# Zero-padded query tiles and score products over 128 rows in an eight-core transformer block

## The chip, the cores and the metric

The kernel runs on the eight cores of one Trainium2 chip. Each core works alone on one batch row; nothing is exchanged. The metric is the device time of one execution on the slowest core, in microseconds. On each core TensorE multiplies matrices, VectorE (DVE) and ScalarE (ACT) read its results out of PSUM and prepare its operands, GpSimd (POOL) builds constants and does work between SBUF tiles, and SyncE (SP) issues nearly all DMAs. The engines run their own instruction streams and wait for each other by semaphores.

## The reference

A vision-transformer block on 513 tokens of width 256 (16 heads of 16), cut to what matters:

```python
h = einsum('bhid,oi,od->bho', x, weighted_sum, weight)      # tokenizer, x is (8, 512, 256, 4)
h = concatenate([cls_tok, h], axis=1)
# attention, causal mask, on the layer norm of h
Q, K, V = heads(z @ WQ), heads(z @ WK), heads(z @ WV)
score = softmax(Q @ K.T / sqrt(16) + mask)
h = h + (score @ V) @ WO
# mixture of experts, top 2 of 8 by a router's softmax, on the layer norm of h
t = einsum('bsh,ehr->bser', z, w1) * mw[..., None]
h = h + gelu(einsum('bser,erf->bsf', t, w2)) @ lin2_w + lin2_b
```

## The kernel before

Operands of most products are split into a high part and a rest (names ending in _hi and _lo), and three products of the parts replace one of full precision. ScalarE writes the high part and VectorE (for some weights GpSimd) the rest.

**Order.** There is no planner. `STREAMS` names some twenty streams of steps by a letter, and the string `WEAVE` is their order, written out by hand: each letter takes the next step of its stream. Every engine walks the same `SCHEDULE` and issues, for each step, its own part of it. So the string sets the order on all engines and on SP's queue at once, and an instruction that waits holds everything behind it on its engine.

**Opening.** Eight x tiles (x 0 to 7) land by DMA. For each, ScalarE makes x_hi and VectorE x_lo (step `rest`, L1100). The steps `tok` multiply them with the tokenizer's weights into two PSUM banks, one for each pair of token tiles (streams k and K); a step is six products of 256 columns. When a pair is complete, `h` copies it out and takes the variance, `z` normalises, `zt` transposes by TensorE (L419) and splits, and `qk` multiplies with the query and key weights. The first half of the tokens is pair 0, the second half pair 1.

**Stacks.** Two heads share a slot of the tiles qs and ks: partitions 0 to 63 hold the even head, 64 to 127 the odd one, each with its high and low parts stacked along the contraction, and two rows (48 and 49 of the 64) that hold the maximum later. The step `stack` writes four slots at a time: four products over 64 rows each for k and for q (L485), then VectorE writes ks (L1138) and ScalarE qs (L913).

**Scores.** The first pass (step `max`, stream m, 22 units) writes the causal mask into PSUM by a product of 128 rows (L554), adds the score products over 64 rows (L558), the even head on the upper half of the array and the odd one on the lower half, and VectorE reduces the unit to its maxima (L1174). After the maxima of eight heads and half of the tokens, `shift` combines them with the class token's scores (cs), `shifted` transposes them, and SP writes them into two rows of each head's queries (L743). The second pass (step `exp`, streams A and B, 24 units) repeats the score products transposed (L577); ScalarE writes their exponentials to one of seven tiles pt (L958); GpSimd clears what lies above the diagonal (L841); `pv` multiplies with the values in four column strips of 32 (L596). Both passes and the stacks take turns in two PSUM double banks, the ring `scores`: a unit's products wait until the unit two before it has been read out.

**After attention.** `att` and `wo` project (L529), the second norm, the router and the experts follow, and the feed-forward products (`mid`, `lin`, through L412) fill the last third.

Of the kernel before, what the change touches and what calls it, by code (L numbers as in the profile page):

```python
# [4 lines left out]


# [1 line left out]

# [5 lines left out]
ACT = mybir.ActivationFunctionType  # L14
AX_X = mybir.AxisListType.X
F32 = mybir.dt.float32
F32R = mybir.dt.float32r
# [3 lines left out]
P = 128  # L21
B, S, IN, DD = 8, 512, 256, 4
# [7 lines left out]
HALF = S // 2  # L30
# [12 lines left out]
ROWS = 64  # L43
PAIRS = HH // 2
ROW_M = 3 * DK
# [1 line left out]
BLOCKS = {Q_HIGH: (0, 1), Q_LOW: (2,), K_HIGH: (0, 2), K_LOW: (1,)}  # L47
QK_ORDER = (0, 2, 1, 3)
SLOTS = NH // 2
PT_SLOTS = 7  # L50
G_SLOTS = 3
LIN_LAG = 2

# [1 line left out]
def rows_of(e):  # L55

    return slice(ROWS * e, ROWS * (e + 1))
# [67 lines left out]
    "f": [("seed", 0)] + FFN_A[:-1] + FFN_B[:1] + FFN_A[-1:] + [("store", 0), ("seed", 1)] + FFN_B[1:] + [("store", 1)],  # L125
}
WEAVE = """
gggwgwgoxo kxkKwxrrKr xkxkKKruKk ohkxkwxkul hrxKoKKrrr lzzuzzjzjj hjzluujjcq
qjjmlmhmql mvqhcmsmmv mmAAlDAsmc mmmahmmamA macAAaamaA saAaamaamh amcBaaaBaa
amBaabBlmm amhcahBBbm bbbBBbsbaa bbbbaBlbBa aBBlaBlBhb bbbBBbbbaa fabbbbbabb  # L130
bbMfbMbfMM bMfbfMfbMb Mbfffffbff fbbfffffff ffffffffff fffff
"""


# [75 lines left out]
def build(nc, xT, cls_tok, wrow, wsT, wqk, wv, wo, rw, rb, w1, w2, lw, lb, out):  # L210
    ctx = ExitStack()
    with ctx:
        def sb(name, shape, dt=F32):
            return ctx.enter_context(nc.sbuf_tensor(name, shape, dt))

        def sem(name):
            return ctx.enter_context(nc.semaphore(name))
# [52 lines left out]
        z = sb("z", [P, NT + 1, D])  # L270
        stats, mv = sb("stats", [P, NT + 1, 6]), sb("mv", [P, NT + 1, 2])
        veps, rstd = sb("veps", [P, NT + 1]), sb("rstd", [P, NT + 1])
        qs, ks = sb("qs", [P, SLOTS, S], F32R), sb("ks", [P, SLOTS, S], F32R)
        va = sb("va", [P, NT, NH, 2 * DK])
        kc = sb("kc", [P, HT])
        kblk_hi, kblk_lo = sb("kblk_hi", [P, HT, NH], F32R), sb("kblk_lo", [P, HT, NH], F32R)
# [25 lines left out]
            sem(n) for n in ("tok_w", "cls_in", "wqk_loaded", "wv_loaded", "w1_loaded", "small_in", "w2_in", "lw_in"))  # L302

        wrow_in, row_full, ones_set, warm_set = sem("wrow_in"), sem("row_full"), sem("ones_set"), sem("warm_set")
        x_in = [sem(f"x_in{i}") for i in range(KX // 2 + 1)]
        consts, dve_step = sem("consts"), sem("dve_step")
        identb_ready, va_set, vcls_set = (sem(n) for n in ("identb_ready", "va_set", "vcls_set"))
# [71 lines left out]
        def half_tiles(p):  # L379
            return (2 * p, 2 * p + 1)  # L380
# [25 lines left out]
        def _(pe):  # L406
            T = nc.tensor
# [134 lines left out]
            def max_unit(qt, s0, w):  # L542
                n = P * (qt + 1)
                for s in range(s0, s0 + w):
                    i = 2 * (s // PAIRS) + s % 2
                    scores.taken(pe, ("stack_q", i))
                    scores.taken(pe, ("stack_k", i))
                if (qt, s0) == (0, 0):
                    pe.wait_ge(identb_ready, 1)
                    pe.wait_ge(consts, 12)  # L550
                ps, full = scores.use(pe, ("max", qt, s0, w))

                for e in range(2):
                    T.matmul(ps[:, e, 0:w * n].rearrange("p (h n) -> p h n", h=w)[:, :, n - P:n], identb[:, :],  # L554
                             maskq[:, :].rearrange("p (a n) -> p a n", a=1).broadcast_to([P, w, P]), start=True, stop=False, skip_group_check=True)
                for i in range(w):
                    for e in range(2):
                        ins = T.matmul(ps[:, e, i * n:(i + 1) * n], qs[rows_of(e), s0 + i, qt * P:(qt + 1) * P], ks[rows_of(e), s0 + i, 0:n],  # L558
                                       start=False, stop=True, skip_group_check=True)
                ins.then_inc(full, 1)  # L560

# [6 lines left out]
            def exp_unit(p, g, kt):  # L568
                hh = 4 * g // HH
                if (g % 2, kt) == (0, 0):  # L570
                    pe.wait_ge(shift_in[p][hh], 2 * 16)
                ps, full = scores.use(pe, ("exp", p, g, kt))
                q0 = max(HALF * p, kt * P)
                n = HALF * (p + 1) - q0
                for i in range(2):
                    for e in range(2):
                        ins = T.matmul(ps[:, e, i * n:(i + 1) * n], ks[rows_of(e), 2 * g + i, kt * P:(kt + 1) * P], qs[rows_of(e), 2 * g + i, q0:q0 + n],  # L577
                                       start=(i == 0), stop=True, skip_group_check=True)
                ins.then_inc(full, 1)

# [135 lines left out]
        def _(sp):  # L716
# [22 lines left out]
            def shifted(p, hh):  # L739

                general.taken(sp, ("shift", p, hh))
                for e in range(2):
                    sp.dma_start(qs[ROWS * e + ROW_M:ROWS * e + ROW_M + 2, PAIRS * hh:PAIRS * (hh + 1), HALF * p:HALF * (p + 1)].bitcast(F32),  # L743
                                 mT[HH * e:HH * (e + 1), p, hh, :]).then_inc(shift_in[p][hh], 16)

            def store(p):
# [12 lines left out]
        def _(pool):  # L759
# [35 lines left out]
            def consts_step():  # L795
# [13 lines left out]
                G.memset(va[:, :, :, DK:DK + 1], 1.0).then_inc(va_set, 1)  # L809
                G.memset(va[:, :, :, DK + 1:2 * DK], 0.0).then_inc(va_set, 1)  # L810
                G.memset(vcls[:, :, DK:DK + 1], 1.0).then_inc(vcls_set, 1)

            def cls1():
                norm(variances("cls1"), CLS, 1)
# [45 lines left out]
        def _(act):  # L860
# [49 lines left out]

            def stack(i):
                ps, free = scores.written(act, ("stack_q", i))
                A.activation(qs[:, PAIRS * (i // 2) + i % 2:PAIRS * (i // 2) + PAIRS:2, :], ps[:, :, :], ACT.Copy).then_inc(free, 1)  # L913

            def qk(j, half):
                ps, _ = qk_ring(j).written(act, ("qk", j, half))
# [121 lines left out]
        def _(dve):  # L1038
# [136 lines left out]

            def shift(p, hh):

                for qt in half_tiles(p):
                    for u in max_units(qt, hh)[-2:]:
                        scores.taken(dve, u)  # L1180
# [139 lines left out]
```

## Time and profile before

| | us |
|---|---|
| median of 3 runs | 157.91 (157.17 to 159.81) |
| the profiled execution, its own time | 157.43 |
| its span on the slowest core | 155.6 |
| spans of the eight cores | 152.3 to 155.6 |
| TensorE busy | 136.1 (87%) |
| VectorE busy | 93.0 (60%) |
| ScalarE busy | 75.4 (48%) |
| GpSimd busy | 41.9 (27%) |

The span runs from the first to the last instruction of the program; an execution's time has a little more around it. A matmul's row starts when it is issued to the array and lasts until its last result has left it, so consecutive ones overlap; how fast products follow each other is read from their starts. The letters L and a number are a line of the kernel; line 412 is a helper through which most split products go.

### The profile page before, as it was taken

What the parts mean: (1) busy time and instruction counts of PE and PEld (TensorE: products, weight loads), DVE (VectorE), ACT (ScalarE), POOL (GpSimd) and SP (SyncE); (2) the same over time, 40 slices, a digit from 0 to 9 for tenths busy, and PEclk for the clock granted to TensorE, in tenths of its full rate; (3) what the DMA queues carried; (4) which work ended last, traced back from release to release, by engine and by line L of the source; (5) the groups of instructions that cost most, each with busy time, mean ns of one, the idle gap of its engine ahead of it and who ended that gap; (6) DMA issues with size and microseconds to landing.
All of it is one profiled execution on the core that took longest, in us unless ns stands there. A gap on an engine that the chain in (4) does not pass through costs nothing.

```text
span 155.6 us, 2829 instructions; the slowest of 8 cores (152.3 to 155.6 us)
## 1 busy us (share of the span) xinstructions
PE 136.1 (87%) x1073; PEld 107.0 (69%) x1073; DVE 93.0 (60%) x210; ACT 75.4 (48%) x141; POOL 41.9 (27%) x61
## 2 busy tenths in 40 slices
PE   7789397598788987888999999999999999899992
PEld 3489296597455764355556646676899799799991
DVE  4865744565668394998789848465466546322220
ACT  2860902253442618328576867876415126253342
POOL 6402001110005173645408182892020060000000
PEclk9999969789999999999999999999999999999999
DMA  5899300799000000000000000000000000020001
GB/s 87 251 299 312 99 4 0 179 267 353 11 4 0 0 4 0 6 4 0 4 4 2 0 8 0 0 6 0 0 0 4 0 0 0 4 68 0 0 6 67
DMA packets 4768, 8.00 MB, mean 51 GB/s; under 512 B 721, under 2 KB 2961, under 8 KB 4754
## 3 DMA queue, kind: packets, MB, share of 16 engines
q1 hardware_dynamic: 4752, 7.81, 17.3%
q8 instruction: 9, 0.15, 0.4%
q14 instruction: 5, 0.04, 0.1%
q10 hardware_dynamic: 2, 0.00, 0.0%
HBM read 7.22 MB, written 0.53 MB: 50 GB/s over the span
## 4 chain that ended last, share of the span: by engine, by line
PE 64%; DVE 15%; DMA 7%; ACT 5%; issue 4%; SPq 2%; POOL 0%; ACTq 0%; DVEq 0%
PE bank L412 30%; DVE top L1174 9%; PE double L412 9%; DMA wqk_in<-in_wqk 7%; PE double L577 5%; PE bank L596 4%; PE bank L419 4%; PE bank L529 3%; PE double L558 3%; ACT pt L958 3%; PE double L485 2%; PE double L554 2%; DVE tT_lo L1049 1%; DVE ks L1138 1%; SPq L721 1%
## 5 line engine op out<-in xcount | busy, mean ns | idle before, releaser
L1174 DVE TENSOR_REDUCE top<-double 128x2 f32<-128x768 f32 (+3 forms) x22 | 23.8, 1123 | 4.5 <-PE double L558 4.4
L958 ACT ACTIVATE pt<-double 128x1024 f32<-128x1024 f32 (+1 forms) x24 | 20.3, 883 | 9.9 <-PE double L577 9.8
L1275 DVE TENSOR_TENSOR g_lo<-g,g_hi 128x258 fp32r<-128x258 f32 (+1 forms) x16 | 6.7, 424 | 15.9 <-ACT g_hi L1020 14.5
L412 PE MATMUL bank<-tT_hi,w_hi 128*128 128x258 f32 (+1 forms) x48 | 14.3, 298 | 0.4 <-DVE raw_b L1268 0.3
L773 POOL TENSOR_TENSOR rstd<-veps,minus_half 128x2 f32<-128x2 f32 (+1 forms) x6 | 4.4, 734 | 37.9 <-DVE veps L1059 37.9
L412 PE MATMUL bank<-wtok_hi,x_hi 128*128 128x256 f32 x32 | 10.7, 334 | 4.3 <-DVE x_lo L1100 4.3
L841 POOL TENSOR_SCALAR_AFFINE_SELECT pt<-pt 128x512 f32<-128x512 f32 x16 | 10.1, 647 | 15.2 <-ACT pt L958 15.2
L412 PE MATMUL bank<-tT_lo,w_hi 128*128 128x258 f32 (+1 forms) x48 | 13.6, 283 | 0.0
L412 PE MATMUL bank<-tT_hi,w_lo 128*128 128x258 f32 (+1 forms) x48 | 13.5, 282 | 0.0
L793 POOL TENSOR_TENSOR w_lo<-w_raw,w_hi 128x512 fp32r<-128x512 f32 x8 | 10.1, 1274 | 7.8 <-ACT w_hi L875 7.2
L577 PE MATMUL double<-qs,ks 64*128 64x256 f32 (+1 forms) x96 | 9.7, 302 | 2.2 <-DVE top L1174 1.7
L596 PE MATMUL bank<-pt,va 128*32 128x256 f32 (+1 forms) x192 | 11.4, 350 | 0.0
L577 PEld LDWEIGHTS double<-qs,ks 64*128 64x128 f32 x96 | 6.9, 185 | 6.4 <-DVE top L1174 2.6
L412 PEld LDWEIGHTS bank<-wtok_hi,x_hi 128*128 128x128 f32 x32 | 7.6, 238 | 5.2 <-issue 5.2
L558 PE MATMUL double<-ks,qs 64*128 64x128 f32 (+3 forms) x64 | 10.9, 388 | 0.0
L412 PE MATMUL bank<-wtok_lo,x_hi 128*128 128x256 f32 x32 | 10.5, 327 | 0.0
L412 PE MATMUL bank<-wtok_hi,x_lo 128*128 128x256 f32 x32 | 10.4, 324 | 0.0
L412 PEld LDWEIGHTS bank<-tT_hi,w_hi 128*128 128x128 f32 x48 | 9.1, 189 | 1.3 <-DVE raw_b L1268 0.7
L554 PE MATMUL double<-maskq,identb 128*128 128x128 bf16 (+2 forms) x44 | 7.1, 243 | 2.4 <-DVE top L1174 1.9
L412 PEld LDWEIGHTS bank<-tT_lo,w_hi 128*128 128x128 f32 x48 | 9.1, 189 | 0.0
L412 PEld LDWEIGHTS bank<-tT_hi,w_lo 128*128 128x128 f32 x48 | 9.1, 189 | 0.0
L913 ACT ACTIVATE qs<-double 128x1024 fp32r<-128x1024 f32 x4 | 4.1, 1026 | 7.6 <-PE double L485 7.6
(192 smaller groups left out, 356.0 us busy)
## 6 DMA issues: line engine op xcount, KB each, us to landing
w_raw<-in_w SPq DMA_DIRECT2D x1, 2048.0 KB, 10.7
x_raw<-in_x SPq DMA_DIRECT2D x3, 512.0 KB, 8.0
lw_raw<-in_lw SPq DMA_DIRECT2D x1, 1024.0 KB, 14.0
x_raw<-in_x SPq DMA_DIRECT2D x2, 256.0 KB, 5.5
wqk_in<-in_wqk SPq DMA_DIRECT2D x1, 512.0 KB, 11.0
w_in<-in_w SPq DMA_DIRECT2D x1, 512.0 KB, 11.5
out_h<-outT SPq DMA_DIRECT2D x2, 129.0 KB, 2.2
ws_sb<-in_ws SPq DMA_DIRECT2D x1, 256.0 KB, 3.4
```

The costliest lines, as they stand in the source:

```text
L412: ins = T.matmul(ps, lhs(a), rhs(b), start=first and i == 0, stop=last and i == len(products) - 1, skip_group_check=True)
L419: ins = T.transpose(dst(ps), src, ident[0:n, 0:n])
L529: ins = T.matmul(ps[:, D * i:D * (i + 1)], aT[:, k, i * P:(i + 1) * P], wo_sb[:, k, :], start=(k == 0 and i == 0), stop=(k == HT - 1), ski ...
L554: T.matmul(ps[:, e, 0:w * n].rearrange("p (h n) -> p h n", h=w)[:, :, n - P:n], identb[:, :], maskq[:, :].rearrange("p (a n) -> p a n", a= ...
L558: ins = T.matmul(ps[:, e, i * n:(i + 1) * n], qs[rows_of(e), s0 + i, qt * P:(qt + 1) * P], ks[rows_of(e), s0 + i, 0:n], start=False, stop= ...
L577: ins = T.matmul(ps[:, e, i * n:(i + 1) * n], ks[rows_of(e), 2 * g + i, kt * P:(kt + 1) * P], qs[rows_of(e), 2 * g + i, q0:q0 + n], start= ...
L596: ins = T.matmul(ps[32 * j:32 * j + 32, q0:HALF], va[:, kt, 4 * g + j, :], pt[:, slot, e, i * n:(i + 1) * n], start=(kt == 0), stop=last, ...
L793: G.tensor_tensor(cut(rest), cut(loaded), cut(high).bitcast(F32), ALU.subtract).then_inc(w_part if part == 0 else w_split, 1)
L841: G.affine_select(out=tiles, in_=tiles, compare_op=ALU.is_ge, fill=0.0, base=0, pattern=[[0, 2], [0, 2], [1, P]], channel_multiplier=-1).t ...
L958: A.activation(pt[:, u % PT_SLOTS, :, 0:n], ps[:, :, 0:n], ACT.Exp, scale=DK ** -0.5).then_inc(free, 1)
L1174: V.tensor_reduce(dst, ps[:, :, 0:w * n].rearrange("p e (s n) -> p e s n", s=w), AX_X, ALU.max).then_inc(free, 1)
L1275: V.tensor_tensor(g_lo[:, slot, 0:n], g[:, slot, 0:n], g_hi[:, slot, 0:n].bitcast(F32), ALU.subtract).then_inc(g_lo_ready, 1)
```

## The change

The tile qs gets a second copy: one version in which the odd head's 64 partitions are zero, and one in which the even head's are. The score products of both passes then contract over all 128 partitions, with the two heads of ks in them. GpSimd writes the zeros in four memsets after its constants; ScalarE writes each query stack by two copies of 64 partitions in place of one of 128. The exponential tiles go from seven to five, which makes room. A first score product waits for the zeros, and `shift` waits for the copy of cs. The order string is new: among other things the x products of pair 0 are finished ahead of most of pair 1's, the norm and transposes of the first half stand among those of pair 1, and all stacks but the last stand ahead of the maxima.

```diff
-PT_SLOTS = 7
+PT_SLOTS = 5
...
-gggwgwgoxo kxkKwxrrKr xkxkKKruKk ohkxkwxkul hrxKoKKrrr lzzuzzjzjj hjzluujjcq
-qjjmlmhmql mvqhcmsmmv mmAAlDAsmc mmmahmmamA macAAaamaA saAaamaamh amcBaaaBaa
-amBaabBlmm amhcahBBbm bbbBBbsbaa bbbbaBlbBa aBBlaBlBhb bbbBBbbbaa fabbbbbabb
-bbMfbMbfMM bMfbfMfbMb Mbfffffbff fbbfffffff ffffffffff fffff
+ggggwgKkkk worxoxkrkw KxkoxxrrrK kukxhhwrox rKrxKllzuz KlKuzzKhjj uzjPzljhjj
+jjqvqqhulm qvhmmcmhms mmcmAmscAm mAaAmmhmaa mamahaAAml mAaaAsmmam aamaBlhmbm
+BaaaamBbaB BaaamcBcbb saBbBaBbcB Babbbbbbla bbBaBbBaB aaalbbBalb bbbbabbbbM
+bbfbMMfMfb MbfMfffbfM ffbMbbfbff ffbbffffff ffffffffff fffff
...
-        qs, ks = sb("qs", [P, SLOTS, S], F32R), sb("ks", [P, SLOTS, S], F32R)
+        qs, ks = sb("qs", [P, 2, SLOTS, S], F32R), sb("ks", [P, SLOTS, S], F32R)
...
+                    pe.wait_ge(zeros_set, 4)
...
-                        ins = T.matmul(ps[:, e, i * n:(i + 1) * n], qs[rows_of(e), s0 + i, qt * P:(qt + 1) * P], ks[rows_of(e), s0 + i, 0:n],
+                        ins = T.matmul(ps[:, e, i * n:(i + 1) * n], qs[:, e, s0 + i, qt * P:(qt + 1) * P], ks[:, s0 + i, 0:n],
...
-                        ins = T.matmul(ps[:, e, i * n:(i + 1) * n], ks[rows_of(e), 2 * g + i, kt * P:(kt + 1) * P], qs[rows_of(e), 2 * g + i, q0:q0 + n],
+                        ins = T.matmul(ps[:, e, i * n:(i + 1) * n], ks[:, 2 * g + i, kt * P:(kt + 1) * P], qs[:, e, 2 * g + i, q0:q0 + n],
...
-                    sp.dma_start(qs[ROWS * e + ROW_M:ROWS * e + ROW_M + 2, PAIRS * hh:PAIRS * (hh + 1), HALF * p:HALF * (p + 1)].bitcast(F32),
+                    sp.dma_start(qs[ROWS * e + ROW_M:ROWS * e + ROW_M + 2, e, PAIRS * hh:PAIRS * (hh + 1), HALF * p:HALF * (p + 1)].bitcast(F32),
...
+                pool.wait_ge(va_set, 2)
+                pool.wait_ge(vcls_set, 1)
+                for n, (e, half) in enumerate(itertools.product(range(2), range(2))):
+                    if n:
+                        pool.wait_ge(zeros_set, n)
+                    G.memset(qs[rows_of(1 - e), e, PAIRS * half:PAIRS * (half + 1), :].bitcast(F32), 0.0).then_inc(zeros_set, 1)
...
-                A.activation(qs[:, PAIRS * (i // 2) + i % 2:PAIRS * (i // 2) + PAIRS:2, :], ps[:, :, :], ACT.Copy).then_inc(free, 1)
+                for e in range(2):
+                    ins = A.activation(qs[rows_of(e), e, PAIRS * (i // 2) + i % 2:PAIRS * (i // 2) + PAIRS:2, :], ps[rows_of(e), :, :], ACT.Copy)
+                ins.then_inc(free, 1)
...
+                general.taken(dve, ("cs", p))
```

## Rows read from the trace of the kernel before

**Rows 1.** The page's first line.
```profile
span 155.6 us, 2829 instructions; the slowest of 8 cores (152.3 to 155.6 us)
```

**Rows 2.** The chain of waits, shares of the span by engine.
```profile
PE 64%; DVE 15%; DMA 7%; ACT 5%; issue 4%; SPq 2%; POOL 0%; ACTq 0%; DVEq 0%
```

**Rows 3.** Busy time by stage: from:to length, engines, granted clock, DMA share, GB/s.
```profile
16.00:25.80 9.80, 7.28 (x48) 7.31 (x49) 6.01 (x12) 3.71 (x7) 0.00 (x0) 0.83 0.09 24
25.80:35.80 10.00, 6.71 (x42) 6.01 (x41) 6.13 (x20) 4.36 (x11) 1.63 (x3) 0.83 0.74 199
...
43.70:86.00 42.30, 37.23 (x315) 22.96 (x314) 34.04 (x57) 22.53 (x36) 18.69 (x22) 1.00 0.01 3
86.00:108.00 22.00, 21.25 (x227) 13.51 (x226) 13.61 (x39) 16.38 (x27) 12.52 (x14) 1.00 0.01 3
```

**Rows 4.** Timeline of TensorE, opening: start, length, instruction, count, [idle before, releaser].
```profile
18.52 0.39 PE L412 MATMUL bank<-wtok_hi,x_hi 128*128 128x256 f32 x1 [2.59 <-DVE x_lo L1100]
...
27.36 0.66 PE L419 MATMUL bank<-ident,z 128*128 128x128 f32 x4 [1.15 <-DVE z L1065]
29.48 0.56 PE L412 MATMUL bank<-zT_hi,wqk_hi 128*128 128x256 f32 x1 [1.46 <-issue]
...
35.81 0.35 PE L412 MATMUL bank<-zT_hi,wqk_hi 128*128 128x256 f32 x1 [0.69 <-DVE zT_lo L1049]
```

**Rows 5.** Timeline of ScalarE, opening.
```profile
15.45 1.06 ACT L875 ACTIVATE wqk_hi<-wqk_in 128x1024 fp32r<-128x1024 f32 x1 [4.12 <-DMA wqk_in<-in_wqk]
...
18.50 0.62 ACT L896 ACTIVATE x_hi<-x_raw 128x512 fp32r<-128x512 f32 x1
23.87 0.60 ACT L900 ACTIVATE hn<-bank 128x512 f32<-128x512 f32 x1 [4.76 <-PE bank L412]
```

**Rows 6.** Timeline of VectorE, opening.
```profile
5.69 1.38 DVE L1096 TENSOR_TENSOR wtok_lo<-wtok,wtok_hi 128x512 fp32r<-128x512 f32 x2
...
16.54 1.22 DVE L1106 TENSOR_TENSOR wqk_lo<-wqk_in,wqk_hi 128x1024 fp32r<-128x1024 f32 x1 [1.27 <-ACT wqk_hi L875]
...
18.89 1.89 DVE L1100 TENSOR_TENSOR x_lo<-x_raw,x_hi 128x512 fp32r<-128x512 f32 x3
```

**Rows 7.** Timeline of GpSimd, opening.
```profile
5.06 0.92 POOL L810 MEMSET va<- 128x960 f32 x1
...
13.84 0.93 POOL L773 TENSOR_TENSOR rstd<-veps,minus_half 128x1 f32<-128x1 f32 x1 [7.79 <-DVE veps L1059]
```

**Rows 8.** Timeline of ScalarE around the stacks.
```profile
37.51 0.38 ACT L919 ACTIVATE parts<-double 128x256 fp32r<-128x256 f32 x1 [0.33 <-PE double L412]
...
41.99 1.03 ACT L913 ACTIVATE qs<-double 128x1024 fp32r<-128x1024 f32 x1 [1.08 <-PE double L485]
...
54.92 0.37 ACT L865 ACTIVATE mT<-bank 16x256 f32<-16x256 f32 x1 [0.95 <-PE bank L419]
```

**Rows 9.** Timeline of VectorE around the stacks and first maxima.
```profile
41.53 1.28 DVE L1138 TENSOR_SCALAR ks<-double,minus_ones 128x1024 fp32r<-128x1024 f32 x1 [0.83 <-PE double L485]
...
51.54 1.29 DVE L1138 TENSOR_SCALAR ks<-double,minus_ones 128x1024 fp32r<-128x1024 f32 x1 [1.34 <-PE double L485]
...
54.61 3.49 DVE L1174 TENSOR_REDUCE top<-double 128x8 f32<-128x1024 f32 x3 [0.98 <-PE double L558]
```

**Rows 10.** Timeline of TensorE, one unit of maxima.
```profile
66.03 0.27 PE L554 MATMUL double<-maskq,identb 128*128 128x128 bf16 x2 [0.19 <-DVE top L1174]
66.23 0.51 PE L558 MATMUL double<-ks,qs 64*128 64x512 f32 x2
```

**Rows 11.** Timeline of TensorE, class token's score products.
```profile
37.31 0.17 PE L412 MATMUL bank<-kblk_hi,parts 128*128 128x16 f32 x1
37.34 0.26 PE L412 MATMUL bank<-kblk_lo,parts 128*128 128x16 f32 x1
37.45 0.37 PE L412 MATMUL bank<-kblk_hi,parts 128*128 128x16 f32 x2
```

**Rows 12.** The chain in order of time, second half's feed-forward.
```profile
143.79 2.85 PE bank L412 x24
```

More of the change, by code:

```diff
@@ L7 @@
 from contextlib import ExitStack
+import itertools
 import numpy as np
@@ L127 @@
 WEAVE = """
-gggwgwgoxo kxkKwxrrKr xkxkKKruKk ohkxkwxkul hrxKoKKrrr lzzuzzjzjj hjzluujjcq
-qjjmlmhmql mvqhcmsmmv mmAAlDAsmc mmmahmmamA macAAaamaA saAaamaamh amcBaaaBaa
-amBaabBlmm amhcahBBbm bbbBBbsbaa bbbbaBlbBa aBBlaBlBhb bbbBBbbbaa fabbbbbabb
-bbMfbMbfMM bMfbfMfbMb Mbfffffbff fbbfffffff ffffffffff fffff
+ggggwgKkkk worxoxkrkw KxkoxxrrrK kukxhhwrox rKrxKllzuz KlKuzzKhjj uzjPzljhjj
+jjqvqqhulm qvhmmcmhms mmcmAmscAm mAaAmmhmaa mamahaAAml mAaaAsmmam aamaBlhmbm
+BaaaamBbaB BaaamcBcbb saBbBaBbcB Babbbbbbla bbBaBbaBaB aaalbbBalb bbbbabbbbM
+bbfbMMfMfb MbfMfffbfM ffbMbbfbff ffbbffffff ffffffffff fffff
 """
@@ L304, in build @@
         wrow_in, row_full, ones_set, warm_set = sem("wrow_in"), sem("row_full"), sem("ones_set"), sem("warm_set")
+        zeros_set = sem("zeros_set")
         x_in = [sem(f"x_in{i}") for i in range(KX // 2 + 1)]
```

## The prediction

> **What bounds the kernel now.** I read the page first: the slowest core's span is 155.6 us and the cores lie between 152.3 and that [rows 1]. The profiled execution took 157.43 us, so 1.8 us lie around the span; it stands 0.48 us below the median of the runs, 157.91. The chain of waits gives TensorE 64% and VectorE 15% [rows 2]: TensorE is the bound, and VectorE paces it somewhere. The table of stages says where [rows 3]. From 16.0 to 35.8 TensorE is busy for 14.0 of 19.8 us at a granted clock of 0.83, a mean of stretches at 1.2 and at 2.4 GHz. From 43.7 to 86 (score maxima among exponentials) it is busy for 37.2 of 42.3 us while VectorE has 34.0; from 86 to 108 it is busy for 21.25 of 22.0, with nobody ahead of it. The rest, 47.5 us of feed-forward products, is TensorE without holes, and the change leaves its products as they are. The timeline of TensorE shows what the opening waits for [rows 4]: 2.59 us for x_lo before 18.52, then the first normalised transposes at 27.36, the first query/key products at 29.48 and those of the second half at 35.81. So three things can move the end: the opening, TensorE's load in the two attention stages, and who fills the two score buffers.
>
> **1. The opening: -3.0 us.** Now ScalarE converts the attention weights at 15.45, when they land, and x's last tile at 18.50 [rows 5]; VectorE puts wqk_lo (1.22 us) ahead of four x_lo's and ends these at 20.8 [rows 6]. In the new order both weight conversions still stand ahead of x 6 and 7 on ScalarE, but all x_lo's stand ahead of wqk_lo, and pair 0 of the x products is finished first. By the rows' durations x_lo 6 is there at 18.9. Two steps of six products of 256 columns at 1.2 GHz (0.213 us each, 1.28 a step) close pair 0 at 21.6, where ScalarE now takes it at 23.87 [rows 5]. The chain from there to the first query/key product is 5.6 us now (23.87 to 29.48) and is the same instructions, so it starts at 27.3 instead of 29.48, with the pair-1 products running under it. TensorE then has no long hole, and the dozen slow query/key products (12 x 0.095 = 1.1 us) become fast; the second half's chain takes over and starts at 32.8 instead of 35.81: **-3.0**. Ends: -1.0 if the second half's chain sits behind the first on VectorE, -4.2 if the clock stays up through the first hole too.
>
> **2. The zeros, the added waits, five tiles: 0.** Four memsets of 2048 elements at the 0.92 us for 960 of [rows 7] are 7.8 us of POOL, from 6.0 to 13.9. POOL's next step is at 13.84 [rows 7], the class token's power, whose result is now wanted only after 23. VectorE ran two wtok_lo's in 1.38 us beside the va memset [rows 6, 7], the length that it has elsewhere, so its subtractions don't suffer. If POOL were 2 us later still, nobody would wait. TensorE's wait for the zeros comes 30 us after them. The shift's wait for the cs copy stands once right behind that copy, with a maximum queued behind it: 0 to 0.2, I take 0. With five tiles an exponential waits for value products five units back; once in the order that product is issued behind the exponential's own scores. 0 to 1 us; ScalarE idles far more than that in front of exponentials, so 0. The loads of the shift rows stay eight on SP's queue, but in the new order the first two are issued with fewer units between them and their use, behind which TensorE's next maxima would queue. 0 to 1.5, I take 0.3 inside step 5. The w2 load is issued about 0.5 us later than now and used more than 7 us after its landing: 0.
>
> **3. The query copies: +0.9.** One copy of 128x1024 takes 1.03 us on ScalarE [rows 8]. Two copies of 64 partitions have the same length each (elements along the partition set it: 16 partitions x 256 of mT took 0.37 us where 128 x 256 took 0.38 [rows 8]); back to back 2.0 us. A score buffer is held that long, so a stack's cycle grows from 2.11 us (ks 1.28 and 0.83 idle ahead of it [rows 9]) to about 2.7: three in a row, +1.8. Against it, stacks 2 and 3 no longer stand among the maxima, where VectorE has holes of 1.34 and 0.98 us [rows 9], and the value product v0 lies under the copies: -0.9. Ends: -0.5 (all under v0 and v2) and +3.9 (four times 0.97 on the path).
>
> **4. Products over 128 rows: +3.7 on TensorE, +2.7 on the path.** Now the two products of a pair start within 0.01 us and stream together: the two 64x512 of [rows 10] last 0.51 as one. In full height they follow each other at the feed-forward's pace, 24 products of 256 columns in 2.85 us [rows 12] or 0.119 each; a 128-column one costs what its weight load costs, 0.11 (cs products of 16 columns start 0.11 apart and a pair of them lasts 0.37 where one lasts 0.26 [rows 11]). Extra per unit, one product after the other against the pair at 2.4 GHz (a maximum of 512 columns: 0.43 - 0.215). Maxima: 2 units x 0.67 + 4 x 0.25 + 8 x 0.165 + 8 x 0.215 = 5.4. Exponentials: 16 x 0.25 + 8 x 0.335 = 6.7. Together **+12.1**.
> What comes back is the change between heights. In [rows 10] the masks start at 66.03 and need 0.11; the products start at 66.23, 0.09 late, and their row lasts 0.51 where 512 columns at 2.4 GHz (0.21) and the 0.17 that a row of 16 columns lasts [rows 11] make 0.38: 0.13 of weight load in the open. So a change costs 0.2 us. Counting along both orders there are 91 changes now and 49 after (a maximum loses the one between mask and products and mostly the one behind it; value products keep theirs): 42 x 0.2 = **-8.4**. A drain alone at 0.09 would give -3.8, so TensorE's bill is +3.7, between +2.7 (0.22 each) and +8.3. Of it the maxima's share, about 1.0, falls where VectorE's 1.16 us per maximum (three in 3.49 [rows 9]) paces the stage, and is hidden; were VectorE faster it would cost that 1.0. The exponentials' 2.7 lies on the path, because 14 of the 24 come after the last maximum, where TensorE is full.
> The Trainium skill (TensorEngine Tiling (Array Packing), Theoretical Speedup) says that a contraction of up to 64 rows gains up to twofold from tiling, which speaks against this change. By that alone the step would read +12.1; the rows of the mask and its products put the changes of height against it.
>
> **5. The rest of the order: -1.0.** TensorE idles 5.1 us from 43.7 to 86 and 0.75 after [rows 3]. The new order moves two exponentials, the class token's output product and the transposes of the first half's attention behind the last maximum, 2.7 us of work from the VectorE-paced stage into the full one; that is neutral on TensorE's sum and lets the last maximum come about 4 us earlier. I take 1.3 of the waits as closed, less 0.3 for the shift loads; ends +1.5 and -3.
>
> **Sum:** -3.0 + 0.9 + 2.7 - 1.0 = -0.4 us: a span of 155.2, 157.0 by the profiled execution, 157.5 by the median. I say **157.3**.
>
> **Rivals.**
> *TensorE becomes the bound among the maxima too* (slower). Place: a maximum of 512 columns (0.55 with its masks), an exponential (0.48) and a value product with two changes (0.62) are 1.65 us of TensorE for one VectorE reduction of 1.16 [rows 9]; it decides wherever such a group stands. Then the 22 changes inside the maxima give back only what TensorE could use, half, and step 4 puts 12.1 - 6.2 = 5.9 on the path and step 5 nothing: -3.0 + 0.9 + 5.9 = +3.8, **161.5**. For it: 21.25 of 22.0. Against it: the chain's 15% of VectorE. Chance 0.18. The skill's rule on tiling, above, points here.
> *The drains were on the path everywhere* (faster). All 42 at 0.22 are saved, step 4 costs 1.5, the copies lie under v0 and v2, the opening gives 3.7, and the order closes 2: -3.7 + 0 + 1.5 - 2.0 = -4.2, **153.5**. For it: the clock of 0.83 in both opening stretches and 1.00 later [rows 3], which the transposes among products attack. Against it: the first hole before 18.9 stays. Chance 0.28. The Trainium skill (TensorE: Matmul & The Clock Gate, HAM oscillation) has the clock fall after idling between bursts of products; by it the second slow stretch goes, in which the trace agrees so far that idling stands ahead of both.
> *The doubled copies set the pace*: +3.9 in step 3, so +2.6, **160.3**. For it: every stack waits for its copies. Against it: v0 and v2 stand between. Chance 0.12.
> The change does what it says as far as the diff goes; its one pad step issues nothing, since the score buffers are in use by then.
>
> **How the numbers follow.** Forecast 0.42 (155.5 to 159.5), copies 0.12, faster rival 0.28, slower rival 0.18. Two per cent, 3.2 us, is about what a measurement of this kernel can tell from no change. Forecast and copies are within it, so same 0.54, faster 0.28, slower 0.18. The range, 152.8 to 161.5, reaches to the rivals' values and leaves out their far halves. The forecast's own is 155.5 to 159.5.
>
> **What would show it.** First transposes of z near 25.0 and second-half query/key products near 32.8 (step 1). ScalarE's qs rows x8 at about 1.0 us, and ks rows 2.7 apart (3). Mask and products of a maximum without the 0.09 and products of 256 columns 0.119 apart (4). The last maximum ending near 81.5, and TensorE without holes after it (5). The prediction is wrong if the stage of the maxima shows TensorE without waits, or the second opening stretch still has a clock of 0.83.

## The result

The changed kernel takes **160.62 us** (160.19 to 161.26), beside 157.77 for the kernel before on the same chip: a ratio of 1.021, 95% interval 1.014 to 1.027: slower, and not clearly by more or less than 2%. Ratios are taken from executions in which neither half of the chip ran longer than the other at a lower clock. The prediction said 157.3; the time lies inside its range, but on the side to which it gave 0.18. The profiled execution took 161.26 us, with a span of 159.4 on its slowest core. The page of the changed kernel (the span, busy time by engine, granted clock in 40 slices, the chain of waits, and three groups of instructions), to be read against [rows 1, 2, 8]:

```profile
span 159.4 us, 2840 instructions; the slowest of 8 cores (155.2 to 159.4 us)
PE 143.7 (90%) x1073; PEld 116.4 (73%) x1073; DVE 91.6 (57%) x210; ACT 80.8 (51%) x145; POOL 49.0 (31%) x65
PEclk9999999999755999999999999999999999999999
PE 71%; DVE 9%; DMA 7%; ACT 5%; issue 3%; SPq 2%; POOL 1%; ACTq 0%
L562 PE MATMUL double<-ks,qs 128*128 128x128 f32 (+3 forms) x64 | 17.2, 382 | 0.0
L581 PE MATMUL double<-qs,ks 128*128 128x256 f32 (+1 forms) x96 | 16.1, 295 | 0.9 <-DVE top L1186 0.7
L924 ACT ACTIVATE qs<-double 64x1024 fp32r<-64x1024 f32 x8 | 8.1, 1018 | 4.6 <-PE double L488 4.6
```

Two things stand out. TensorE is the chain to 71% where it was 64%. And the granted clock, which was 0.83 in the opening and 1.00 from 43.7 on [rows 3], is now full in the opening and falls in slices 11 to 13, some 40 to 52 us, behind the stacks. It does so on two of eight cores (3 and 7). The view by cores (span, mean granted clock) of the changed kernel:

```profile
core 2: 155.4 us, clock 1.000
core 3: 159.4 us, clock 0.968
...
core 5: 155.2 us, clock 1.000
...
core 7: 158.0 us, clock 0.978
```

In each of the four executions two or three cores are at 0.968 to 0.978 and 156.8 to 159.4 us; all others but one stand at 154.3 to 156.6. The metric is the slowest core, so those few set it. Core 5 keeps full clock throughout, and so does core 1 of the kernel before, the 152.3 of [rows 1]; the two give the change without the clock. Windows of core 1 before: from the first query/key product, from that of the second half, from the first maximum, and behind the last maximum; length, TensorE's busy time, and further on the granted clock:

```profile
core 1: us, PE busy (x) PEld busy (x) DVE busy (x) ACT busy (x) POOL busy (x), PEclk, DMA share, GB/s
27.40:32.45 5.05, 4.40 (x35) 4.11 (x35) 4.18 (x16) 2.85 (x8) 0.91 (x2) 1.00 1.01 364
32.45:40.30 7.85, 6.91 (x52) 5.70 (x52) 4.46 (x9) 3.14 (x6) 0.00 (x0) 1.00 0.30 89
40.30:82.40 42.10, 37.04 (x314) 22.75 (x313) 33.83 (x57) 22.30 (x36) 18.68 (x22) 1.00 0.01 3
82.40:152.30 69.90, 65.03 (x563) 54.95 (x561) 32.83 (x93) 34.35 (x68) 16.21 (x16) 1.00 0.03 9
```

The same four stages on core 5 of the changed kernel:

```profile
25.30:30.70 5.40, 4.44 (x34) 4.06 (x35) 3.85 (x13) 3.12 (x8) 0.91 (x2) 1.00 0.97 309
30.70:41.40 10.70, 8.86 (x60) 6.21 (x60) 5.86 (x11) 6.97 (x11) 1.30 (x1) 1.00 0.45 139
41.40:80.50 39.10, 35.59 (x290) 24.69 (x290) 29.47 (x47) 22.73 (x33) 15.72 (x18) 1.00 0.01 3
80.50:155.20 74.70, 69.65 (x577) 60.52 (x575) 34.71 (x105) 35.20 (x70) 18.15 (x19) 1.00 0.03 9
```

Read the last three rows of each. From the second half's first product to the end it is 119.85 us before and 124.50 after, **+4.65 at full clock**. TensorE's busy time grows by 5.1 (108.98 to 114.10); its waits grow by 0.9 ahead of the first maximum, shrink by 1.55 among the maxima and grow by 0.2 behind them. On the slowest core, core 3, the same distance is longer by another 3.1:

```profile
31.80:42.00 10.20, 8.52 (x60) 6.21 (x60) 5.37 (x9) 6.82 (x10) 1.29 (x1) 0.99 0.70 225
42.00:52.00 10.00, 9.83 (x43) 7.17 (x39) 3.60 (x8) 6.55 (x7) 3.75 (x3) 0.50 0.01 2
52.00:85.00 33.00, 30.10 (x253) 20.50 (x251) 26.11 (x41) 16.08 (x27) 11.95 (x15) 1.00 0.01 3
85.00:159.40 74.40, 69.92 (x581) 60.74 (x577) 34.97 (x105) 35.38 (x70) 18.17 (x19) 1.00 0.03 9
sum 127.60, PE 118.37 PEld 94.62 DVE 70.05 ACT 64.83 POOL 35.14; mean PE 29.59 PEld 23.65 DVE 17.51 ACT 16.21 POOL 8.79
```

From 42 to 52 TensorE works at 0.50, 1.2 of 2.4 GHz, and issues 43 products where core 5 issues 72. What it did before that is in its timeline on core 3 (start, length, product, and the wait before it); the second and third pair of stacks and the first maximum now stand together, and the third pair waits for both copies (the fourth pair follows at 45.07):

```profile
38.12 1.32 PE L488 MATMUL double<-parts,pick 64*128 64x512 f32 x8
40.33 0.73 PE L488 MATMUL double<-parts,pick 64*128 64x512 f32 x4 [0.89 <-DVE ks L1150]
41.58 0.98 PE L488 MATMUL double<-parts,pick 64*128 64x512 f32 x4 [0.52 <-ACT qs L924]
42.53 1.01 PE L558 MATMUL double<-maskq,identb 128*128 128x512 bf16 x2
42.98 2.16 PE L562 MATMUL double<-ks,qs 128*128 128x128 f32 x8
```

So the theory after the result: at full clock the change costs some 3 us over the whole span (152.3 to 155.2 on these two cores; the cores at 0.995 or more average 152.0 and 155.6 over all executions of the two kernels), because the opening's gain is smaller than the products' bill, and a fall of the clock behind the stacks costs the slowest core 3 more. The rival: the doubled copies and the padded products cost the time by themselves, and the clock only goes along with it.

### The profile page after: what moved, and what is told of

Its sections match the earlier page's. It is cut to its first block, busy times and chain, and to the rows that moved or that the text cites. A ratio compares the mean times of both kernels' runs of the same rounds, so it can differ in the third digit from the quotient of the medians.

```text
span 159.4 us, 2840 instructions; the slowest of 8 cores (155.2 to 159.4 us)
## 1 busy us (share of the span) xinstructions
PE 143.7 (90%) x1073; PEld 116.4 (73%) x1073; DVE 91.6 (57%) x210; ACT 80.8 (51%) x145; POOL 49.0 (31%) x65
## 4 chain that ended last, share of the span: by engine, by line
PE 71%; DVE 9%; DMA 7%; ACT 5%; issue 3%; SPq 2%; POOL 1%; ACTq 0%
PE bank L415 27%; PE double L415 9%; PE double L581 7%; DMA wqk_in<-in_wqk 7%; PE bank L600 7%; PE double L562 7%; PE bank L422 5%; DVE top L1186 4%; PE double L558 4%; PE bank L532 3%; PE double L488 3%; ACT pt L970 1%; ACT qs L924 1%; DVE z L1077 1%; SPq L725 1%
## 5 line engine op out<-in xcount | busy, mean ns | idle before, releaser
L970 ACT ACTIVATE pt<-double 128x1024 f32<-128x1024 f32 (+1 forms) x24 | 21.1, 881 | 13.9 <-PE double L581 13.4
L562 PE MATMUL double<-ks,qs 128*128 128x128 f32 (+3 forms) x64 | 17.2, 382 | 0.0
L581 PE MATMUL double<-qs,ks 128*128 128x256 f32 (+1 forms) x96 | 16.1, 295 | 0.9 <-DVE top L1186 0.7
L581 PEld LDWEIGHTS double<-qs,ks 128*128 128x128 f32 x96 | 12.9, 189 | 4.4 <-DVE top L1186 2.3
L600 PE MATMUL bank<-pt,va 128*32 128x256 f32 (+1 forms) x192 | 12.2, 352 | 0.0
L562 PEld LDWEIGHTS double<-ks,qs 128*128 128x128 f32 x64 | 10.5, 219 | 0.7 <-issue 0.3
L924 ACT ACTIVATE qs<-double 64x1024 fp32r<-64x1024 f32 x8 | 8.1, 1018 | 4.6 <-PE double L488 4.6
L558 PE MATMUL double<-maskq,identb 128*128 128x128 bf16 (+2 forms) x44 | 8.1, 268 | 2.0 <-DVE top L1186 1.4
## 6 DMA issues: line engine op xcount, KB each, us to landing
wqk_in<-in_wqk SPq DMA_DIRECT2D x1, 512.0 KB, 11.2
```

The costliest lines, as they stand in the source:

```text
L562: ins = T.matmul(ps[:, e, i * n:(i + 1) * n], qs[:, e, s0 + i, qt * P:(qt + 1) * P], ks[:, s0 + i, 0:n], start=False, stop=True, skip_grou ...
L581: ins = T.matmul(ps[:, e, i * n:(i + 1) * n], ks[:, 2 * g + i, kt * P:(kt + 1) * P], qs[:, e, 2 * g + i, q0:q0 + n], start=(i == 0), stop= ...
L600: ins = T.matmul(ps[32 * j:32 * j + 32, q0:HALF], va[:, kt, 4 * g + j, :], pt[:, slot, e, i * n:(i + 1) * n], start=(kt == 0), stop=last, ...
L924: ins = A.activation(qs[rows_of(e), e, PAIRS * (i // 2) + i % 2:PAIRS * (i // 2) + PAIRS:2, :], ps[rows_of(e), :, :], ACT.Copy)
L970: A.activation(pt[:, u % PT_SLOTS, :, 0:n], ps[:, :, 0:n], ACT.Exp, scale=DK ** -0.5).then_inc(free, 1)
```

## The experiments

Ratios are to the kernel before, on the same chip. The second, sixth and eleventh kernel have none; there the spans of the cores in the profiled execution are read.

**1. Both passes back over 64 rows**, with all else as changed:

```diff
-qs[:, e, s0 + i, qt * P:(qt + 1) * P], ks[:, s0 + i, 0:n]
+qs[rows_of(e), e, s0 + i, qt * P:(qt + 1) * P], ks[rows_of(e), s0 + i, 0:n]
...
-ks[:, 2 * g + i, kt * P:(kt + 1) * P], qs[:, e, 2 * g + i, q0:q0 + n]
+ks[rows_of(e), 2 * g + i, kt * P:(kt + 1) * P], qs[rows_of(e), e, 2 * g + i, q0:q0 + n]
```

> The changed kernel with the score products of both passes back over 64 rows; zeros, doubled query copies, five tiles and the new order stay. Theory C (clock): the loss is made by the stretches at 1.2 GHz from about 42 to 52 us on two to four of the eight cores, behind the stacks whose copies were doubled, and the slowest core sets the time; heights come out even. It expects 159.5 to 161 us, cores with a clock near 0.97 to 0.98, and undisturbed cores near 155 us of span. Theory H (height): the loss is 12 us more products against 8 us of changes of height; it expects about 157.5 and undisturbed cores near 152.5.

Measured: 167.34 us, ratio 1.060 (1.051 to 1.068), beyond either theory. Not two cores but all eight fall, and for 24 to 37 us. The stage of the maxima on core 6:

```profile
52.00:87.00 35.00, 34.01 (x215) 16.82 (x214) 22.42 (x33) 14.26 (x23) 11.24 (x14) 0.56 0.01 3
```

So taking the padding away does not give back its cost: in the new order, with the waits at the stacks as they are, the clock stays up among the maxima with the padded products and not without them.

**2. The kernel before with the new order of the opening only** (steps up to the last query/key product; the rest as before):

```diff
-gggwgwgoxo kxkKwxrrKr xkxkKKruKk ohkxkwxkul hrxKoKKrrr lzzuzzjzjj hjzluujjcq
+ggggwgKkkk worxoxkrkw KxkoxxrrrK kukxhhwrox rKrxKllzuz KlKuzzKhjj uzjzljhjjj
...
```

> The kernel before with the new order up to the last query/key product and the old order behind it; 64 rows, single query copies, seven tiles. Both theories give the opening its 3 to 4 us on the slowest core (154 to 155 us, cores with a clock of 1.00). Under theory C the old order behind it must not let the clock fall; if it does, the slowest core stays near 157.

Measured: 164.91 us, spans of 158.0 to 163.0, where some 157 was expected at worst. The opening itself came out as expected, with the second half's products at 30.5 to 31.8. But all cores then fall at 36 to 55 us, as core 6 shows:

```profile
16.00:36.00 20.00, 15.12 (x118) 13.95 (x117) 13.56 (x37) 9.59 (x21) 3.02 (x4) 1.00 0.51 143
36.00:54.00 18.00, 15.49 (x70) 10.04 (x70) 8.19 (x11) 3.07 (x3) 1.27 (x1) 0.53 0.08 27
```

Work that fills the opening is missing behind it: from 33 to 56 us TensorE on core 6 now waits 1.7 us for qs and 1.6 for kblk_lo, for neither of which it waits there in the kernel before. The waits moved, and the low clock with them.

**3. The changed kernel in the whole old order** (128 rows, two copies):

```diff
-ggggwgKkkk worxoxkrkw KxkoxxrrrK kukxhhwrox rKrxKllzuz KlKuzzKhjj uzjPzljhjj
+gggwgwgoxo kxkKwxrrKr xkxkKKruKk ohkxkwxkul hrxKoKKrrr lzzuzzjzjj hjzluujjcq
...
```

> The changed kernel with the whole order of before: products over 128 rows, zeros, doubled copies, five tiles. Theory C expects the opening's slow stretches of before and the work between the stacks of before, so 158 to 159. Theory H expects the kernel before plus 3 us or more, 161 to 163, on undisturbed cores too.

Measured: 165.64 us, ratio 1.050 (1.041 to 1.058), beyond either theory. TensorE's waits from 34 to 62 us on core 0 of this kernel show the copies (who waits, for whom, total, times, longest):

```profile
PE double L558 <- ACT qs L924: 2.2, 2, 1.2
PE double L488 <- DVE ks L1150: 0.9, 1, 0.9
PE double L558 <- DVE top L1186: 0.7, 1, 0.7
PE double L581 <- DVE top L1186: 0.6, 1, 0.6
PE double L488 <- DVE top L1186: 0.6, 2, 0.3
PE double L488 <- ACT qs L924: 0.5, 1, 0.5
```

In the old order the doubled copies cost 2.7 us of waits for qs; the kernel before has none for qs there, and the changed kernel 0.5 to 1.0. That is what the new order does with the stacks. All cores also fall between 52 and 63 us, behind these waits.

**4. Unused products behind the stacks.** The changed kernel with six products of 512 columns, whose results nobody reads, at the third and fourth pair of stacks:

```diff
+                    if i >= 2:
+                        for _ in range(2 if name == "stack_k" else 1):
+                            T.matmul(bank[2][:, :], warm[:, :], zeros(4), start=True, stop=True, skip_group_check=True)
                     ps, full = scores.use(pe, (name, i))
```

> The changed kernel with six unused products of 512 columns in front of the products of stacks 2 and 3 (two for k, one for q), written to a bank that is idle there. Theory C expects no stretch at 1.2 GHz from 42 to 52, all eight spans within 1.5 us of each other near 155.5 and a time of 157 to 157.5. Theory H expects the time of the changed kernel, 160 to 161, less what a clock may give on single cores.

Measured: 158.35 us, ratio 1.006 (1.003 to 1.008), 0.85 above what theory C expected and 1.65 below theory H. In the profiled execution all cores stand at 155.1 to 156.6 with a clock of 0.993 or more. The waits on core 5 shrink to 0.3, and the products behind them keep full speed:

```profile
38.34 0.61 PE L487 MATMUL bank<-warm 128*128 128x512 bf16 x2
39.20 0.73 PE L491 MATMUL double<-parts,pick 64*128 64x512 f32 x4 [0.26 <-DVE ks L1153]
39.86 0.39 PE L487 MATMUL bank<-warm 128*128 128x512 bf16 x1
40.55 0.73 PE L491 MATMUL double<-parts,pick 64*128 64x512 f32 x4 [0.30 <-ACT qs L927]
```

This run adds work and takes 2.3 us less. For these 2.3 us the rival falls: they are the clock's, and their place is the stacks. The rest of the loss, the longer spans at full clock, is as the rival says and stays. Whether the same six products elsewhere would do as well, no run tests. The Trainium skill (TensorE: Matmul & The Clock Gate, HAM oscillation) has the clock drop when TensorE idles between bursts of products. The idling in its example is a longer wait, for a DMA; here the fall stands behind several waits of 0.3 to 0.9 us at the stacks and goes when they are filled, so the trace agrees in kind only.

**5 and 6. One pass over 64 rows**, each on top of the fourth kernel: the exponentials' products (5) or the maxima's (6), by one of the two edits of the first experiment.

> The changed kernel with the unused products at stacks 2 and 3, and with the exponentials' score products alone back over 64 rows (maxima stay over 128). Theory C2 (the height of the products holds the clock in the stages of maxima and exponentials): the 24 units of exponentials stream half as long and bring back changes of height, and the clock falls again for some stretches from 55 on; 160 to 164 us, clocks below 0.97. Theory H (height is only a bill at full clock): the exponentials' share of the bill comes back, 158.35 - 2.7 = 155.7 us, clocks at 0.99 or above.

> The same with the maxima's products alone back over 64 rows (exponentials stay over 128). Theory C2: most units from 50 to 81 us are maxima, so the clock falls there on most cores; 161 to 165 us. Theory H: the maxima were about even, 157.5 to 158.5 us, clocks at 0.99 or above.

Exponentials over 64 rows: 157.81 us, ratio 1.004 (1.001 to 1.008), between the two theories and as good as the fourth kernel. Cores without a fall need 122.8 to 123.2 us from the second half's first product to the end, where the fourth kernel's need 125.0 in the mean: in these two profiled executions the padding of the exponentials costs 2.1 us at full clock. Over all executions the cores at a clock of 0.99 or more have mean spans of 154.3 against 155.9 us, so it is **1.6 to 2.1 us**. Four of the eight cores pay part of it back in slow stretches, two near 56 us and two near 70. Maxima over 64 rows: 167.62 us, beyond theory C2, which had the mechanism; cores without a fall need 123.5 to 123.8, and their mean span over all executions is 155.0 (six cores), so the maxima's padding costs **0.8 to 1.3 us**, but the clock goes on five cores. The same window on core 3 and on core 4 of the sixth kernel:

```profile
52.00:87.00 35.00, 34.21 (x180) 20.36 (x178) 19.21 (x29) 12.30 (x20) 10.57 (x14) 0.50 0.01 3
...
52.00:87.00 35.00, 32.44 (x273) 21.05 (x274) 26.07 (x48) 20.36 (x32) 14.84 (x20) 1.00 0.01 3
```

180 products against 273 in the same time. In the fourth kernel, with 128 rows in both passes, all eight cores show 1.00 in this window. Whether it is the height of the products or the shorter time for which they stream that loses the clock, no run separates.

**7. One copy of the queries**, on top of the fourth kernel; the odd heads' queries are left out and their partitions hold zeros, so that ScalarE copies each stack once:

```diff
-                for e in range(2):
+                for e in range(1):
                     ins = A.activation(qs[rows_of(e), e, PAIRS * (i // 2) + i % 2:PAIRS * (i // 2) + PAIRS:2, :], ps[rows_of(e), :, :], ACT.Copy)
```

> The changed kernel with the unused products at stacks 2 and 3, and with one query copy of 64 partitions in each stack; the odd heads' queries are left out (zeros take their place, written by GpSimd). It prices the doubled copies at a clock that stays up. If step 3's +0.9 was right, 157.3 to 157.8; if all four lie on the path, 154.5; if they are hidden, 158.3.

Measured: 158.34 us against 158.35 (ratios of 1.005 and 1.006, on two chips). In the new order, with the unused products at the stacks, the second copy costs nothing that can be measured.

**8. The kernel before with unused products in its opening** (18 of 512 columns, ahead of the waits there):

```diff
-gggwgwgoxo kxkKwxrrKr xkxkKKruKk ohkxkwxkul hrxKoKKrrr lzzuzzjzjj ...
+gggwgwgoxo kxkKwxrrKr xkxkKKruPP PPPPPPKkoh kxkwxkulhr xKoKKrrrlz zuPPPPzzPP PPPPjzjjhj ...
```

> The kernel before with 18 unused products of 512 columns where TensorE waits in the opening (8 before the second x products of pair 1's second half, 4 before the first half's transposes, 6 before the first query/key product). If the opening's slow stretches are what the new opening took away, the spans draw together near 152 and the time is 154 to 155 us, under both kernels. If the clock does not matter there, 157.7 as before.

Measured: 161.21 us, ratio 1.025 (1.018 to 1.033), beyond both expectations. The opening is at full clock on all cores, and six of eight finish at 152.1 to 153.2. But in every execution at least one core falls later, here core 2 (span 160.5), at the stacks and again among the maxima:

```profile
16.00:33.00 17.00, 16.56 (x121) 13.86 (x121) 11.19 (x29) 7.46 (x16) 1.62 (x3) 1.00 0.37 114
38.00:46.00 8.00, 7.09 (x35) 4.90 (x32) 3.34 (x4) 3.76 (x5) 0.00 (x0) 0.57 0.03 10
62.00:77.00 15.00, 14.69 (x88) 7.39 (x86) 9.71 (x15) 5.64 (x11) 6.74 (x10) 0.54 0.01 3
```

**9, 10 and 12. Looking for a version that beats both.** The ninth is the fourth with six more unused products (P) in the opening's hole and 64 rows for the 14 exponential units behind the last maximum:

```diff
-ggggwgKkkk worxoxkrkw KxkoxxrrrK kukxhhwrox ...
+ggggwgKkkk worxoxkrkw KxkoxxrrrK PPPPPPkukx hhwrox ...
...
+                late = SCHEDULE.index(("exp", p, g, kt)) > max(j for j, s in enumerate(SCHEDULE) if s[0] == "max")
+                        rows = rows_of(e) if late else slice(0, P)
```

The tenth is the eighth with unused products at its stacks too:

```diff
+                    if i >= 1:
+                        for _ in range(2):
+                            T.matmul(bank[2][:, :], warm[:, :], zeros(4), start=True, stop=True, skip_group_check=True)
```

The twelfth is the changed kernel with the late exponentials of the ninth and no unused products; the second value projection (v) moves to ahead of the third pair of stacks (q):

```diff
-jjqvqqhulm qvhmmcmhms
+jjqvqvqhul mqhmmcmhms
```

> The changed kernel with the unused products behind its stacks (as in the experiment on the stacks), six more unused 512-column products ahead of the eleventh token step, where the opening waits, and the last 14 of the 24 units of exponentials (all that stand behind the last maximum) with products over 64 rows again. Clock theory: TensorE keeps full clock through the maxima as with 128 rows everywhere, and what the 64 rows gave at full clock (2.3 us for all 24 units, some 1.6 us for these 14, which are the larger ones) is won without the falls seen at 56 and 70 us: no core below 0.99, spans 153.6 to 155, 156.6 to 157 us in all, just under the kernel before. Rival: the exponentials' 64 rows lose the clock wherever they stand: falls at 82 to 102 us on some cores, spans of 156 to 157 on them and 158 us or more in all.

> The kernel before with the 18 unused products in the waits of its opening and twelve more behind its second, third and fourth pair of stacks. Clock theory: the falls at 38 to 46 us go, cores stand at 152.5 to 154 (some 0.5 to 1 us of unused products on the path), and the time depends on whether one core still falls among the maxima (62 to 77 us in the earlier experiment): 155 to 156 us where none does, 158 to 161 where one does. Rival: a core that falls does so for its own reasons, whatever is put into the waits: one core is again at 158 to 161 with a stretch of half clock near 38.

> The changed kernel without any unused products: the second value projection (twelve products, 1.5 us of TensorE) is moved from behind the last pair of stacks to ahead of the third, and the 14 units of exponentials behind the last maximum are over 64 rows. Theory: the stacks need work in their waits, real or unused alike; the value projection fills the 0.88 and 0.53 us waits at the third pair, the first maximum comes about 0.5 us later at full clock, the 14 units give back 0.8 to 1.6, no core falls below 0.99 and the time is 157 to 158 us. Rival: the hole has only moved, to the fourth pair, which has now nothing behind it (its waits grow from 0.5 to about 2 us): some cores fall there to half clock for 3.4 to 10 us and the time is 159 to 161 us.

Measured: the ninth 158.08 us, ratio 1.006 (1.002 to 1.010): no core falls, spans 154.4 to 156.3, but no better than the fifth. Its clock theory held, its time did not: over all executions the cores at full clock average 155.6 us, 0.2 below the fourth's where 1.6 was expected; six more unused products stand ahead of them, and no run separates the two. The tenth 162.28 us, ratio 1.022 (1.014 to 1.031): the stacks keep their clock, and seven of eight cores fall among the maxima over 64 rows instead, where its theory had allowed for one. Core 6:

```profile
33.00:52.00 19.00, 17.94 (x122) 10.99 (x121) 11.17 (x17) 7.69 (x11) 2.50 (x2) 1.00 0.17 52
52.00:80.00 28.00, 27.06 (x173) 15.47 (x172) 18.02 (x28) 11.00 (x22) 12.37 (x16) 0.63 0.01 2
```

The twelfth 160.24 us, ratio 1.012 (1.003 to 1.022): its rival was right. The waits at the third pair are filled by real work, those at the first maximum, at the fourth pair and behind it are longer, and four cores fall at 45 to 57 us; TensorE's waits on core 7, 41 to 49 us:

```profile
PE double L558 <- DVE ks L1152: 1.4, 2, 0.9
PE double L558 <- ACT qs L926: 0.8, 1, 0.8
PE double L488 <- DVE top L1188: 0.7, 1, 0.7
```

No version here beats the kernel before (157.7 to 158.0 on the same chips).

**11. Five tiles alone**, on the kernel before (`PT_SLOTS = 5`).

> The kernel before with five tiles of exponentials instead of seven and nothing else. By the prediction's second step this costs nothing: the cores that have no slow stretch stay at 151.5 to 152.5 us and the time at 157 to 158.5. Rival: ScalarE then waits for tiles that the value products still hold, TensorE waits behind it for double banks, and the last exponential of an undisturbed core comes 0.5 us or more later than 101.3 less what its opening gained; the time 158 to 160.

Measured: the core without a fall, core 5, has a span of 151.8 us. TensorE's wait for exponentials (pt) at L577 from 52 us on is 0.5 us in two waits, as on core 1 before. From the second half's first product to the end it needs 119.8 us, as core 1 before. The other cores fall in the opening as before's do, and the median of 161.42 carries these falls and tells nothing of the tiles. Five tiles cost nothing that core 5 shows.

## Why the prediction was wrong, point by point

The sum of the prediction was -0.4 us on the slowest core; measured is +3.8 (155.6 to 159.4). Term by term: opening -4.0 for -3.0; waits ahead of the first maximum +0.9 for +0.9; products over 128 rows +5.1 for +2.7; waits among the maxima and behind them -1.35 for -1.0; the clock behind the stacks +3.1 for nothing. So two steps failed: a term for the clock is missing, and step 4 was given about half of what it costs.

Seen from the cores at full clock, 2.9 of the 3.8 are work (152.3 to 155.2) and the other 0.9 the clock: its fall cost the slowest core 3.3 us before, in the opening, and 4.2 after, behind the stacks. Experiment 4 fits that: it holds the clock on all cores, comes to 158.35 and still does not beat the kernel before.

**The first step that failed: the clock behind the opening was a constant in the sum.** The prediction read 0.83 and then 1.00 in [rows 3] and let the change act on the first of them only. It took the fall of the clock after waits as a price of the opening, and did not ask what the same mechanism makes of the place where its own step 3 put three stack cycles in a row, each with a wait. Its list of signs looked for a low clock in the opening alone. Experiments 2 and 4 show it in both directions: moving work from the stacks into the opening takes the clock there from all cores, filling the waits gives it back.

**Step 1, opening: mechanism right, gain 1.0 larger.** The first half's z transposes come at 24.3 on the slowest core (said 25.0, before 27.36; the pair of transposes ahead of them, at 23.4, is the class token's), the second half's products at 31.8 (said 32.8, before 35.81 [rows 4]). At full clock the gain is 1.7 us (32.45 to 30.70); the other 2.3 lies beside the low clock that the slowest core before had in its opening.

**Step 2, zeros, waits and five tiles: 0.** Experiment 11 bears out the tiles; nothing waits for zeros in the trace.

**Step 3, query copies: +0.9, as said; what the second copy is worth depends on the rest.** The waits ahead of the first maximum grow by 0.9: on core 5 TensorE waits 0.9 for ks, as on core 1 before, and new are 0.5 for qs and 0.3 for parts. The ks copies start 3.2 and 2.2 us apart on core 3, 2.7 in the mean, as predicted. With the unused products in place the second copy is free (experiment 7): without it TensorE on core 5 waits for ks instead. In the old order it is 2.7 us of waits (experiment 3), inside the ends given.

**The second step that failed, step 4: products over 128 rows were mis-sized.** At full clock, core 1 before against core 5 after, the maxima's rows go from 10.9 to 15.7 us and the exponentials' from 9.7 to 16.1: +11.2 for the predicted 12.1. TensorE's bill is +5.1, so the 42 fewer changes (41 by the shapes of the products in the two traces: 64 rows, strips of 32 columns, or the whole array) gave back 6.1, or 0.145 us each if all of it is theirs, and not 0.2 [rows 10]. A unit of the changed kernel, on core 0, shows which half of the 0.2 stayed:

```profile
73.17 0.29 PE L558 MATMUL double<-maskq,identb 128*128 128x128 bf16 x2
73.27 0.71 PE L562 MATMUL double<-ks,qs 128*128 128x512 f32 x2
```

The products are no longer late behind the masks, so the 0.09 is gone. But their row lasts 0.71 where the prediction's own 0.43 for two of 512 columns and the 0.17 of a short row make 0.60: 0.11 of the 0.13 that it had taken for weight load in the open is still there, without a change of height. And the bill did not hide: among the maxima TensorE is busy for 35.6 of 39.1 us and VectorE for 29.5. The prediction had put 2.7 on the path and the maxima's share under VectorE. Experiments 5 and 6 place 1.6 to 2.1 of it in the exponentials and 0.8 to 1.3 in the maxima; the rest, 1.7 to 2.7, no run isolates, since with both passes over 64 rows every core lost its clock. The Trainium skill (TensorEngine Tiling (Array Packing), Key Properties) says that a change of tiling mode drains TensorE; the 0.09 us by which the products stood late behind the masks [rows 10], gone at equal height, agrees with it.

**Step 5, the order: right on the waits, not on the date.** Waits among the maxima shrink by 1.55 (said 1.3). The last maximum ends at 80.5 to 81.0 on undisturbed cores (said 81.5), but that is the opening's gain: counted from the second half's first product it comes at 49.9 us on core 1 before and at 49.8 on core 5 after, and not some 4 us earlier. On the slowest core it ends at 85.3.

**The rivals.** *TensorE becomes the bound among the maxima* named a time, 161.5, nearer to the 160.62 than the forecast, and half of its mechanism is there: TensorE's whole bill, 5.1 where this rival had 5.9, is on the path. But the stage still has 3.5 us of waits, which shrank as step 5 said, and its +3.8 was met only with the clock's 0.9. *The drains on path everywhere* is out. *The doubled copies set the pace* named 160.3, the nearest of all, and had the right place, the stacks; that is luck, as of its 3.9 us of copies the path shows at most the 0.9 of step 3. None of them had the clock falling in a new place. That undisturbed cores end at 155.2 to 156.1, beside the 155.2 predicted, is luck: an opening at full clock from the start made up for step 4.

**What stays open.** Why two cores in eight fall, and not all, with the same instructions and waits: in the changed kernel cores 0 and 3 have nearly the same waits at the stacks, and only core 3 falls. Also open is why the maxima over 64 rows keep the clock in the profiled execution of the kernel before, where seven of eight cores fall in the opening, and lose it on one core or more in the kernels whose opening is at full clock (experiments 1, 6, 8 and 10).

## What to carry to other kernels

The granted clock belongs in the sum for every stage whose waits an edit moves: work taken from one hole opens another, and on eight cores the one that falls sets the time. Read undisturbed cores and the slowest core apart before explaining a difference. Padding that costs TensorE several us can still be what holds the clock, so its removal is worth measuring rather than adding up.

## What the runs showed of the hardware that was not expected

- Among the maxima of the new order, products over 64 rows left TensorE's clock falling on all eight cores (experiment 1) and on five (experiment 6, down to 0.50 from 52 to 87 us), where products over 128 rows in both passes kept it at 1.00 (experiment 4).
- Six products that nobody reads, at the stacks, made the changed kernel 2.3 us faster; twelve at the stacks of the old order, on top of 18 in its opening, made it no faster (162.28 against 161.21 us), with a clock of 0.63 among its maxima.
- A copy of 64 partitions by 1024 elements takes ScalarE 1.018 us, 128 by 1024 took 1.03 [rows 8]: half the partitions save next to nothing.
- At equal height the first product of a maximum no longer starts late behind its mask, but some 0.1 us stays at each unit of 512 columns (a row of 0.71 us against 0.60).
